# First graph layer: where in the chunk sequence the next group's softmax steps stand

**Profile.** The page is one execution under the profiler, slowest core; times in us unless marked ns, Lnnn a source line. Parts: engine busy times, 40 slices in busy tenths (PEclk is TensorE's granted clock), DMA queues, the critical chain, the costliest instruction groups (busy, mean ns, idle before and its releaser), DMA issues. The chain is left out here.

```text
span 1878.7 us, 26858 instructions
## 1 busy us (share of the span) xinstructions
PE 1699.1 (90%) x9004; PEld 1465.1 (78%) x9004; DVE 1051.4 (56%) x2245; ACT 662.1 (35%) x1133; POOL 656.5 (35%) x788
## 2 busy tenths in 40 slices
PE   7999688899999999539999996899999999999999
PEld 7999675677776777429999996688888888888888
DVE  3236126766766766246757562556565665565563
ACT  2444434344444443223222220424334334233241
POOL 4113264643344420134322301343343443433430
PEclk9999758998889889759999998799999999999999
DMA  9223121322222211253232314253443533534431
GB/s 244 70 63 89 34 69 46 69 63 68 68 62 68 63 35 34 67 113 96 91 111 81 113 59 139 67 175 101 156 145 109 168 125 118 183 101 137 165 101 68
DMA packets 110335, 184.84 MB, mean 98 GB/s; under 512 B 38542, under 2 KB 69580, under 8 KB 110142
## 3 DMA queue, kind: packets, MB, share of 16 engines
q1 hardware_dynamic: 89150, 105.09, 17.8%
q0 software_dynamic: 21120, 78.91, 15.0%
HBM read 120.74 MB, written 63.21 MB: 98 GB/s over the span
## 5 line engine op out<-in xcount | busy, mean ns | idle before, releaser
L1876 PE MATMUL f_p_row<-w1s,f_hs 128*128 128x384 f32 x1440 | 286.6, 338 | 0.0
L1029 PE MATMUL a_p_h<-a_xt,w1s 128*128 128x512 f32 x1080 | 283.1, 413 | 0.0
L1430 PE MATMUL b_p_row<-w2s,b_xt 128*128 128x384 f32 x1440 | 273.5, 346 | 0.0
L1860 PE MATMUL f_p_h<-f_xt,w1s 128*128 128x512 f32 x1080 | 269.2, 396 | 0.0
L1430 PEld LDWEIGHTS b_p_row<-w2s,b_xt 128*128 128x128 f32 x1440 | 257.0, 194 | 0.3
L1876 PEld LDWEIGHTS f_p_row<-w1s,f_hs 128*128 128x128 f32 x1440 | 252.1, 188 | 0.0
L1029 PEld LDWEIGHTS a_p_h<-a_xt,w1s 128*128 128x128 f32 x1080 | 206.3, 198 | 43.4 <-issue 2.2
L1860 PEld LDWEIGHTS f_p_h<-f_xt,w1s 128*128 128x128 f32 x1080 | 198.6, 188 | 42.7 <-issue 0.3
L1587 POOL DMA_INDIRECT wraw<-layer,f_stage x80 | 77.6, 970 | 234.4 <-PE f_p_t L1824 231.8
L1712 DVE TENSOR_TENSOR f_xt<-f_p_t,f_xt 128x384 fp32r<-128x384 f32 x160 | 88.6, 554 | 110.8 <-ACT f_xt L1625 110.5
L1599 POOL TENSOR_TENSOR f_x<-f_x,wraw 128x768 f32<-128x768 f32 x76 | 138.6, 1834 | 22.1 <-DMA f_x<-in_x_dram 21.5
(11 more groups left out here) (294 smaller groups left out, 2892.5 us busy)
## 6 DMA issues: line engine op xcount, KB each, us to landing
f_x<-in_x_dram SPq DMA_DIRECT2D x80, 384.0 KB, 5.4
out_dram<-f_res SPq DMA_DIRECT2D x80, 384.0 KB, 5.7
layer<-a_rows SPq DMA_DIRECT2D x60, 256.0 KB, 3.0
layer<-b_rows SPq DMA_DIRECT2D x40, 384.0 KB, 2.6
o_key<-in_dst_dram SPq DMA_DIRECT2D x1, 2500.0 KB, 18.1
o_w1raw<-in_L_gnn_W_dram SPq DMA_DIRECT2D x1, 2304.0 KB, 9.8
wraw<-in_L_gnn_W_dram SPq DMA_DIRECT2D x8, 288.0 KB, 30.5
wraw<-in_L_ffn_w_dram SPq DMA_DIRECT2D x16, 144.0 KB, 8.5
```

What stands on the lines that cost most here:

```text
L1029: mm = pe.matmul(out, lhs(x), rhs(y), start=start and i == 0, stop=stop and i == 2, skip_group_check=True)
L1430: mm = pe.matmul(ROW[u % 4][:, 0:HALF], xt[:, w, x, kk, t * P:(t + 1) * P], w2s[:, y, kk, h * HALF:(h + 1) * HALF], start=kk == 0 and i == ...
L1860: mm = pe.matmul(H[(w + m) % 2][:], s["f1"][:, x, kk, m * P:(m + 1) * P], xt[:, w, y, kk, :], start=kk == 0 and i == 0, stop=kk == KC - 1 ...
L1876: mm = pe.matmul(ROW[u % 3][:, 0:HALF], hs[:, x, m, t * P:(t + 1) * P], s["f2"][:, y, m, cols], start=False, stop=m == FC - 1 and i == 2, ...
```

**Old kernel.**

| what | value |
|---|---|
| time, median of 3 runs | 1885.22 us (1883.57 to 1886.19) |
| profiled execution: its own time, its span | 1880.87 us, 1878.7 us |
| TensorE matmul, busy | 1699.1 us (90% of the span) |
| VectorE / ScalarE / GpSimd, busy | 1051.4 / 662.1 / 656.5 us |
| 500 to 550 us (inside the first layer): PE / DVE / ACT busy | 46.19 / 33.66 / 21.21 us |
| the same stretch: granted TensorE clock | 0.91 |
| nine products of 128x512, at 535.21 us / at 547.33 us | 2.32 / 4.19 us |
| the two aggregations behind the statistics (L898, L899) | 0.21 and 0.15 us |

**Computes.**

```python
h = (x @ W).reshape(n, heads, out_c)              # 768 x 768, 8 heads of 96
al_s = jnp.einsum('nhc,hc->nh', h, a_src)
al_d = jnp.einsum('nhc,hc->nh', h, a_dst)
e = jax.nn.leaky_relu(al_s[src] + al_d[dst], 0.2)
m = jax.ops.segment_max(e, dst, num_segments=n)
ex = jnp.exp(e - m[dst])
z = jax.ops.segment_sum(ex, dst, num_segments=n)
alpha = ex / (z[dst] + 1e-16)
out = jax.ops.segment_sum(h[src] * alpha[:, :, None], dst, num_segments=n)
```

**Modification.** Logits and running maximum move from chunk 3 to chunk 2 of the group before. The running sum moves from chunk 4 to chunk 3, and the division, now a function of its own, stays in chunk 4. The broadcast and its two copies to SBUF move from chunk 0 of their own group to chunk 5 of the group before. The statistics of group g+2 move from ahead of the scans of chunks 3 and 5 to behind the sum in chunk 3 and behind the division in chunk 4. On ScalarE the second normalisation of the next group moves behind the two evictions of chunk 0. No computation is added or removed.

```diff
@@ ScalarE
                 for m in range(6):
+                    if first and m == 0:
+                        ab_copy(0, 0)
                     if nxt and m < 2:
-                        if m == 0:
-                            normalise(g + 1, 1 - w, 1)
                         high(g + 1, 1 - w, 2 * m)
-                    if m == 0:
-                        ab_copy(g, w)
                     if not (first and m == 0):
                         elu(g if m else g - 1, (m - 1) % 6)
                     if nxt and m < 2:
                         high(g + 1, 1 - w, 2 * m + 1)
-                    if nxt and m == 3:
+                    if nxt and m == 0:
+                        normalise(g + 1, 1 - w, 1)
+                    if nxt and m == 2:
                         logit_copy(g + 1)
                     if m >= 2:
                         rows_copy(g, m - 2)
...
-                    if nxt and m == 3:
+                    if nxt and m == 2:
                         exps(g + 1)
                     if chain and m == 4:
                         normalise(g + 2, w, 0)
+                    if nxt and m == 5:
+                        ab_copy(g + 1, 1 - w)
@@ VectorE
                 dve.wait_ge(chain_done, STEPS * G + 5)
                 dve.tensor_scalar(rcp, run_sum[:, 1:GE + 1], 1e-16, None, ALU.add)
                 dve.tensor_tensor(expo[:, 0, :], expo[:, 0, :], run_sum[:, 0:GE], ALU.mult).then_inc(chain_done, 1)
+
+            def softmax_divide(G):
                 dve.wait_ge(chain_done, STEPS * G + 6)
...
             softmax_sum(0)
+            softmax_divide(0)
...
                     if nxt and m < 2:
                         low(g + 1, 1 - w, 2 * m)
-                    if chain and m == 3:
-                        moments(g + 2, w, 0)
-                    if chain and m == 5:
-                        moments(g + 2, w, 1)
                     scan_chunk(g, w, m)
                     if nxt and m < 2:
                         low(g + 1, 1 - w, 2 * m + 1)
+                    if nxt and m == 2:
+                        softmax_max(g + 1, 1 - w)
                     if nxt and m == 3:
-                        softmax_max(g + 1, 1 - w)
+                        softmax_sum(g + 1)
+                        if chain:
+                            moments(g + 2, w, 0)
                     if nxt and m == 4:
-                        softmax_sum(g + 1)
+                        softmax_divide(g + 1)
+                        if chain:
+                            moments(g + 2, w, 1)
@@ TensorE
                     products(g, w, m, 0)
                     if nxt and m < 2:
                         turn(g + 1, 1 - w, 2 * m)
-                    if nxt and m == 3:
+                    if nxt and m == 2:
                         logits(g + 1, 1 - w)
                     products(g, w, m, 1)
-                    if m == 0:
-                        spread(g)
+                    if isinstance(g, int) and g == 0 and m == 0:
+                        spread(0)
+                    if nxt and m == 5:
+                        spread(g + 1)
                     if m >= 2:
                         tail(g, m - 2)
```

**Predicted.** TensorE was taken to bound the first layer; more waiting less the clock's gain nets 1.5 to 2 us more in each of eight groups, about nothing in the ninth: 14 us more, 1899 us (1885 to 1910).

**After the run.** The kernel now needs 1.9% more time.

The changed kernel takes 1917.89 us (median of four runs, 1914.81 to 1923.31) beside 1884.96 us for the kernel before on the same chip: a ratio of 1.0191, 95% interval 1.0162 to 1.022. It is slower by about 33 us. The profiled execution took 1917.59 us, with a span of 1915.5 us.

The account below looks back on a forecast made before the run.

Parts of the forecast that it names:

- The direction and the chain: At the broadcast: TensorE there after 15.2 us, division after 21.5 us, so 6.4 us wait a group; slower, chance 0.78.
- The old waits: Where a group begins in the first layer: three waits of 13.3, 12.9 and 9.4 us, 35.6 us in all, vanish.
- The clock: Clock falls in the new wait too; part of the slow stretch passes idle, 0.5 to 1 us less loss a group.
- The way to the other side: Low clock almost wholly inside the wait gives back 4 us a group, about 1871 us; chance of faster 0.13.

**Why the prediction was right about the wait and wrong about the size.**

The change makes the kernel slower because TensorE now waits for the division of the next group's softmax at the end of every group, and because it then works through the start of the next group at half clock. Idle time in the first layer grew by 22.4 us and the time for the same matmuls by 13.8 us, together 36.2 us in the profiled executions. The prediction was 1899 us (1885 to 1910), 14 us more than before: about 19 us of added waiting (2.4 us in each of eight groups) less 4 to 8 us given back by the clock. The measured kernel takes 1917.89 us, 33 us more.

- **The direction and the chain: right.** The prediction said that the statistics (1.91 us and some 0.4 us) and one chunk's scan (2.46 us) now lie on the path to the division, so that it ends 21.5 us behind the start of chunk 3's products, while TensorE needs its result after 15.2 us. The trace shows 21.3 and 15.2 us. The wait was forecast at 6.4 us and came out at 6.1 us in eight groups; in the ninth, which has no statistics, it was forecast at about the old 4.0 us and is 3.9 us. With the first statistics moved out of the chain, the wait fell by 17.5 us in all and the time by 18.2 us. With the broadcast put back to its old place, the wait went altogether, and the kernel took 1862.94 us instead of 1917.89 us.
- **The old waits: right.** The prediction said that the three waits of 35.6 us at the beginning of a group would vanish. 2.5 us of them are left, one wait of 1.3 us and one of 1.2 us.
- **The clock: wrong, and this is the step that failed.** The prediction said that "part of the slow stretch then passes while TensorE stands still" and put this at 0.5 to 1 us less loss in a group, 4 to 8 us less in eight groups. The matmuls took 13.8 us longer instead. Part of the slow stretch does pass in the wait: the granted clock stays at 1.00 for the first 2.7 to 4.2 us of a wait of about 6.1 us, falls to 0.50, and is there for the last 1.9 to 3.5 us. But the prediction's sum needs a slow stretch that keeps its length, and that was wrong. It grew from between 3 and 10 us at the start of a group to between 10 and 14 us, and the work done in it, over nine starts, from 59.5 to 90.9 us. So TensorE is idle at 2.4 GHz for more than half of the waiting time (27.8 of 49.2 us in the eight groups) and then does 8 us of work or more at 1.2 GHz. The broadcast, which ran at full clock before, takes 4.0 us instead of 2.1 us, 16.1 us more over the layer (39.8 us against 23.7 us); the other matmuls together took 2.3 us less. Worked out from the granted clocks, the clock was at half for about 2 x (1 - 0.88) x 537 = 129 us of the layer, idle time included, against 2 x (1 - 0.91) x 501 = 90 us before. When the wait was filled with 5.6 us of products that nobody reads, the clock held, and the kernel took 1889.9 us: 28 us less for more work, although the broadcast was not released any earlier. Why the slow stretch is longer behind one long wait than among several short ones was not taken apart.
- **What was left out.** The sum treated all groups as the steady one. From the first product to its copy of logits, the first group took 365.8 - 279.5 = 86.3 us, against 356.5 - 278.1 = 78.4 us before, 7.9 us more. Part of that is two waits of 1.75 and 0.81 us, at a turn and at the logits of the next rows, that the kernel before didn't have there. The rest was not taken apart; it holds the first of the nine waits at the broadcast and the slow work behind it.
- **The way to the other side: it did not happen.** The prediction named a low clock that passes almost wholly inside the wait as the strongest way to a faster kernel. Of slow stretches of 10 to 14 us, 1.9 to 3.5 us passed there in eight groups and 0.2 us in the ninth.

The Trainium skill, on its page "TensorE: Matmul & The Clock Gate", section "Part 1: The HAM clock gate (the "warmup" mystery)", says that "the default state is throttled, and activity releases the throttle". The runs agree: the granted clock was at 0.50 behind the idle wait, and at 1.00 through the same place where useless products filled it.

Why the kernel with the early broadcast isn't simply mended by a shorter chain was seen as well: with the division directly behind the sum, the wait fell to 1.6 us in a group, but 19.7 us of new waits came up at the tail and at the turn of the rows, and the kernel took 1890.2 us. With the wait filled, the broadcast ran at its new place at full clock, so the place alone does not bring the low clock. The early broadcast with neither a wait nor filling ahead of it was not tried.

**What to carry to other kernels.**

When a step is moved earlier on the engine that bounds the kernel, count both ways to it from one common start: here 15.2 us on TensorE against 21.3 us on VectorE, which gave the wait to within 0.3 us. Work that fills another engine's idle time (the statistics, which had stood where VectorE waited for the logits) is free only there; moved behind the next step, it is on the path. And a wait of TensorE costs a second time where the clock falls behind it: read the granted clock in short stretches around the wait, and charge the first work behind it at half speed (here 8 to 11.5 us of work behind each wait) rather than hope that the slow time is spent standing still.

**What the runs showed of the hardware.**

- In eight idle waits of about 6.1 us TensorE kept its full clock for 2.7 to 4.2 us; the clock was at half for the last 1.9 to 3.5 us, and stayed there through 8 to 11.5 us of unbroken work (504.3 to past 512 us in one group, 557.0 to past 567 us in the next).
- Before, waits of at most 1.7 us each, several at the start of a group with little work between them, were enough to bring the clock to half (0.50 from 542 to 552 us).
- A wait of about 4.0 us left the matmuls of the layer as slow as one of 6.1 us did (466.6 and 468.3 us busy).
- Useless matmuls paid for themselves: 50.4 us of them made the layer's own matmuls 35.5 us faster, and since they stood in time that was idle anyway, the kernel became 28 us faster.
